# A transformer layer with routed experts: norm steps of the first half taken singly, and the work behind them two tiles later

### What is the reference?

```python
x = x + layernorm(attn(layernorm(x)))          # x: 8 x 512 x 128
x = x + layernorm(ffn(layernorm(x)))

def attn(x):                                   # per batch, 16 heads of width 8
    scores = (Q @ K.T + einsum('bhid,ijd->bhij', Q, rel_emb)) / sqrt(8)
    return (softmax(scores) @ V) @ Wo.T + bo

def ffn(x):
    cw = gate(x)     # softmax(x @ gw + gb); 4 of 8 groups by their best two, 4 of 32 experts
    y = sum(cw[:, e] * ((silu(x @ w1[e] + b1[e]) * (x @ w3[e] + b3[e])) @ w2[e] + b2[e])
            for e in range(32))                # inner width 64
    return y + (silu(x @ sw1 + sb1) * (x @ sw3 + sb3)) @ sw2 + sb2
```

### Which lines change?

VectorE takes one step of `norms(0)` per tile, instead of two, from tile 51 on (`single=51`), so its ten steps end in tile 54 instead of tile 52. Everything that follows is set two tiles later on all three engines: TensorE's transposes of the normed rows (54 to 56), ScalarE's copies out of them (54 to 56), VectorE's low part (55 to 57), the logits (56 to 58), their maximum (57 to 59), the exponentials (58 to 60) and the gate's steps, which start in tile 61 instead of 59. The gate has nine steps, one per tile up to tile 67, so the last two now run behind the loop, after the second half's reciprocals.

```diff
 AT = dict(rows=(2, 10, 22, 25), rows_out=(2, 11, 23, 26), late=14, late_out=15, values=17, values_out=18,
           out_bias=20, out_bias_out=21, mix=4,
-          sums=37, spread=40, attn_out=44, attn=45, project=47, norms=48, normedT=54, normedT_out=54, low=55,
-          logits=56, logit_max=57, gate_exp=58, gate=59)
+          sums=37, spread=40, attn_out=44, attn=45, project=47, norms=48, normedT=56, normedT_out=56, low=57,
+          logits=58, logit_max=59, gate_exp=60, gate=61, single=51)
...
-GATE_STEPS = {t: 1 for t in range(59, TILES + LAG)}
+GATE_STEPS = {t: 1 for t in range(61, TILES + LAG)}
...
                 if t >= AT["gate"]:
                     for _ in range(GATE_STEPS.get(t, 0)):
                         next(gating, None)
-                else:
+                elif t < AT["single"]:
                     for at, part in parts:
                         if t >= at:
                             next(part, None)
```

### What does the profiler show before the change?

The page is one execution under the profiler, slowest core; times in us unless marked ns, Lnnn a source line. Parts: engine busy times, 40 slices in busy tenths (PEclk is TensorE's granted clock), DMA queues, the critical chain, the costliest instruction groups (busy, mean ns, idle before and its releaser), DMA issues.

```text
span 153.6 us, 4545 instructions; the slowest of 8 cores (152.0 to 153.6 us)
## 1 busy us (share of the span) xinstructions
PE 143.5 (93%) x1762; PEld 112.6 (73%) x1762; DVE 116.7 (76%) x316; ACT 98.5 (64%) x246; POOL 63.9 (42%) x88
## 2 busy tenths in 40 slices
PE   5998999999999999999998999899999999999970
PEld 4866366666567878878765776687999799999960
DVE  2777999797975877775899779726997897787663
ACT  3338699777667877855989899715579535343310
POOL 6288479799999995399011000020110000010001
PEclk9999999999999999999999999999999999999996
DMA  3001123004687207600000000000000000001001
GB/s 93 12 16 44 55 83 92 11 0 140 152 173 237 62 4 171 124 0 4 2 4 0 0 4 2 4 4 0 0 4 2 0 0 6 0 0 38 0 0 34
DMA packets 7039, 6.07 MB, mean 40 GB/s; under 512 B 739, under 2 KB 6378, under 8 KB 7018
## 3 DMA queue, kind: packets, MB, share of 16 engines
q1 hardware_dynamic: 6640, 5.64, 14.2%
q10 hardware_dynamic: 378, 0.14, 0.3%
HBM read 5.01 MB, written 0.77 MB: 38 GB/s over the span
## 4 chain that ended last, share of the span: by engine, by line
PE 56%; issue 15%; ACT 12%; DVE 11%; POOL 4%; POOLq 1%; DVEq 0%; ACTq 0%
PE T L1121 10%; PE O L1282 8%; ACT probs L1012 8%; PE S L1255 6%; PE S L1246 5%; DVE neg_max L730 4%; PE T L1359 4%; PE S L1329 3%; PE S L1330 2%; PE S L1331 2%; POOL qp L514 2%; PE T L1137 2%; PE Y L1214 1%; DVE probsT L737 1%; PE Y L1130 1%
## 5 line engine op out<-in xcount | busy, mean ns | idle before, releaser
L730 DVE TENSOR_REDUCE neg_max<-S 128x1 f32<-128x512 f32 x64 | 41.1, 685 | 12.4 <-PE S L1255 11.9
L1012 ACT ACTIVATE probs<-S,neg_max 128x512 f32<-128x512 f32 x64 | 43.5, 691 | 2.8 <-DVE neg_max L730 2.7
L1121 PE MATMUL T<-ident,probs 128*128 128x128 f32 x256 | 33.7, 273 | 0.9 <-ACT probsT L1020 0.6
L1121 PEld LDWEIGHTS T<-ident,probs 128*128 128x128 f32 x256 | 28.6, 141 | 2.2 <-issue 0.9
L1020 ACT ACTIVATE probsT<-T 128x512 f32<-128x512 f32 x35 | 20.8, 600 | 14.0 <-PE T L1121 13.7
L485 POOL TENSOR_TENSOR stats<-stats,mhalf 128x2 f32<-128x2 f32 (+1 forms) x7 | 5.2, 746 | 56.4 <-DVE stats L619 56.4
L1075 ACT ACTIVATE act<-S,late_cols 128x256 f32<-128x256 f32 x30 | 14.2, 474 | 17.0 <-PE S L1331 16.0
L1246 PE MATMUL S<-k_stack,qc 96*32 96x512 f16 (+11 forms) x320 | 20.1, 340 | 1.1 <-ACT k_stack L1003 0.4
L737 DVE COPY probsT<-T 128x512 f32<-128x512 f32 x29 | 19.8, 682 | 1.0 <-PE T L1121 1.0
L1255 PE MATMUL S<-toep,qp 128*128 128x264 f16 (+23 forms) x128 | 18.5, 267 | 0.0
L864 DVE SCALAR_TENSOR_TENSOR h_sb<-S,late_cols,act 128x256 f32<-128x256 f32 x30 | 14.5, 484 | 5.2 <-PE O L1359 3.8
(11 more groups left out here) (214 smaller groups left out, 221.1 us busy)
## 6 DMA issues: line engine op xcount, KB each, us to landing
toep<-embedding_lines_dram SPq DMA_DIRECT2D x2, 192.0 KB
k_stack<-splits_dram SPq DMA_DIRECT2D x3, 128.0 KB, 2.5
q_stack<-splits_dram SPq DMA_DIRECT2D x3, 96.0 KB, 2.1
x_in<-in_L_attn_x SPq DMA_DIRECT2D x1, 256.0 KB, 3.3
splits_dram<-h_sb SPq DMA_DIRECT2D x1, 256.0 KB, 2.1
out_dram<-xn SPq DMA_DIRECT2D x2, 128.0 KB, 1.8
splits_dram<-act SPq DMA_DIRECT2D x1, 192.0 KB, 2.6
w<-in_L_ffn_sw SPq DMA_DIRECT2D x2, 64.0 KB, 3.0
```

Source lines behind the costliest of these rows:

```text
L730: V.tensor_reduce(neg_max[:, t:t + 1], S[t % NS][:, :], AX, ALU.max, negate=True).then_inc(s_m, 1)
L1012: A.activation(probs[:, t % NE, :], S[t % NS][:, :], ACT.Exp, bias=neg_max[:, t:t + 1], accum_out=sums[:, t:t + 1]).then_inc(s_e, 1)
L1121: last = pe.transpose(bank[:, t * P:(t + 1) * P], src[:, t, :], ident[:, :])
```

### How fast was the old version?

| | |
|---|---|
| measured time, median of 3 runs | 155.18 us (154.43 to 162.41) |
| the profiled execution's own time | 155.28 us |
| its span, slowest core | 153.6 us (the 8 cores: 152.0 to 153.6) |
| granted clock of the cores | 0.990 to 1.000 |
| TensorE matmul busy | 143.5 us, 93% |
| VectorE busy | 116.7 us, 76% |
| ScalarE busy | 98.5 us, 64% |
| GpSimd busy | 63.9 us, 42% |

### Faster or slower?

New time over old: 0.9975, so close to no change.

The kernel with the change takes 154.55 us in the median of 22 runs (154.05 to 155.05) against 154.96 us for the kernel before; the ratio is 0.9975, with a 95% interval of 0.9966 to 0.9983. That is 0.39 us less (0.0025 x 154.96), with an interval of 0.26 to 0.53 us: a small gain that is clear of noise, and far inside the 2% bound.

What follows compares the result with a forecast made beforehand. TensorE was taken as nearly the bound, held only where another engine is late. 155.18 us less the 0.62 us hold plus about 0.2 us given back made 154.8 us, range 153.7 to 155.8 us, within 2%: 0.94.

Steps and rivals of the forecast that it cites:

- The 0.62 us hold goes: TensorE before the transposes of the normed half: coming two tiles later, it finds the norm's last step done; 0.62 us won.
- that second hold: TensorE near tile 60: a marked hold of 0.21 us, listed among three that sum to at most 1.46 us.
- About 0.2 us given back: Term of the sum over the attention loop's tiles 48 to 63: about 0.2 us of the 0.62 us is lost again.
- The time of 154.8 us: Whole kernel: 155.18 - 0.62 + about 0.2 us given back, forecast as 154.8 us.
- The last transposes were to start 0.2 to 0.6 us earlier: TensorE's last transposes of probabilities: start 0.2 to 0.6 us before 97.45 us, carried to the end.
- The logits might be held some 0.15 us: VectorE's 0.99 us wait for ScalarE's half-precision copy, now before tile 58's maxima, may hold the logits, say 0.15 us.
- the strongest way to the other side: Last pair's maxima: delayed by the full 0.86 us wait, 0.62 us won, so 155.4 us; no separate chance given.
- The maxima of tile 62 start as before: VectorE's row maxima of the last pair: walking the engines forward, they start at about 94.5 us as before.
- The gate's last two steps behind the second reciprocals cost nothing: VectorE behind the second reciprocals: it has 3.9 us idle there, so the two steps are free.

### Why was the prediction right?

Stretch below is TensorE's time from half 0's projection to the last transposes of probabilities in the attention loop; a hold is idle time of over 0.15 us ahead of a group of its instructions. The stretch is 22.55 us before and 22.15 us after, nothing behind it became shorter, and its 0.40 us is the 0.39 us that the time fell by (ratio 0.9975; the medians are 154.96 and 154.55 us).

**The main cause.** The transposes of the normed half no longer stand on TensorE's path two tiles too early, where they waited 0.62 us for VectorE's last norm step; and that step no longer delays the row maxima of tile 54. Together this is worth 0.72 us, and part of it is given back because the gate's work also moves two tiles later, which costs 0.32 us. The net is 0.32 - 0.72 = -0.40 us. The gate's move was run alone on the kernel before, and the norm's part is what the rest of the change then adds; a second pair of kernels, with the gate later still, gives the norm's part independently:

| norm's steps and transposes | gate's exponentials, VectorE's gate steps from | stretch, us |
|---|---|---|
| as before | tile 58, 59 (the kernel before) | 22.55 |
| as before | tile 60, 61 | 22.87 |
| transposes two tiles later, double steps | tile 60, 61 | 22.37 |
| transposes two tiles later, single steps | tile 60, 61 (the change) | 22.15 |
| transposes two tiles later, single steps | tile 60, 63 | 22.05 |
| as before | tile 65, 66 | 22.23 |
| transposes two tiles later, single steps | tile 65, 66 | 21.51 |
| single steps alone | tile 58, 59 | 23.50 |

With the gate at tiles 60 and 61 the norm's part is worth 22.87 - 22.15 = 0.72 us, with the gate at 65 and 66 it is worth 22.23 - 21.51 = 0.72 us again. Of it the later transposes are 0.50 us and the single steps on top of them 0.22 us (22.87 to 22.37 to 22.15 us), in this order; the other way round the single steps alone are a loss (0.95 us). "The later transposes" stands for all that was shifted with them, ScalarE's copies, VectorE's low part, the logits and their maximum; these were not moved one by one.

Point by point:

- **"The 0.62 us hold goes"**: right, and too small as a term. No hold shows before the normed transposes after the change (at 86.06 us). Up to the transposes of tile 60 TensorE was 1.06 us ahead, not 0.62 us: the norm's part accounts for 0.70 us of it, and 0.36 us come from the gate's move, which takes away the 0.21 us hold at tile 59 (with the gate alone moved TensorE was 0.36 us ahead there). The prediction named that second hold but counted nothing for it.
- **"About 0.2 us given back"**: right in kind, too small in size. The hold before the last transposes grew from 0.63 to 1.30 us, 0.67 us, and just as much with the gate alone moved (1.29 us). Net of both, 1.06 - 0.67 = 0.39 us against the predicted 0.62 - 0.2 = 0.42 us: as holds the two terms were undersized by 0.44 and 0.47 us and cancel. Taken by cause, as the table has it, the errors are smaller, 0.72 us for 0.62 us and 0.32 us for 0.2 us, and cancel as well. So the closeness of the net is luck; that it would be a small gain was not.
- **The time of 154.8 us** was counted from 155.18 us, the median of three executions; over 22 the kernel before takes 154.96 us. The last transposes were to start 0.2 to 0.6 us earlier; they start 0.40 us earlier.
- **The logits might be held some 0.15 us**, as VectorE waits for ScalarE's copy: this didn't show. They start at 88.26 us with no hold marked on TensorE's multiplications.
- **The wait for the gate's exponentials, now ahead of the last maxima, as the strongest way to the other side**: the place was right, the carrier was wrong. VectorE's wait grew from 0.86 to 1.26 us, but with it taken away (gate steps from tile 63) the last maxima started 1.57 us earlier and the stretch fell by 0.10 us only. The limit is ScalarE: it runs its instructions in order and had no marked idle time from 91.72 us on, and the gate's four instructions took 0.52 us ahead of the last probabilities. With them moved behind the copy that releases the last transposes (tile 65), the stretch fell a further 0.54 us and the kernel took 154.17 us, 0.51% below before. The Trainium skill, Perfetto Trace Analysis, section "Tensor Engine Instruction (MATMUL, LD_WEIGHTS)", states that ScalarE and VectorE execute as strict FIFOs. The trace agrees: the exponentials of tile 62 started 0.16 us earlier though their maxima were 1.57 us earlier.
- **"The maxima of tile 62 start as before"**: nearly. They start 19.37 us into the stretch against 19.61 us.
- **The gate's last two steps behind the second reciprocals cost nothing**: right. From half 1's projection to the end it is 47.1 us in both kernels (one core of eight took 0.15 us more after the change), and the transposes of the gate's weights are not held.

That the single steps are the gain by themselves is refuted: alone they lengthen the hold before the normed transposes from 0.62 to 1.66 us, and the kernel took 156.10 us, 0.71% more than before.

What stays open: the late gate on the kernel before (exponentials at tile 65) shortens the stretch by 0.32 us and the mean core span by 0.21 us, while the ratio of times is 1.0004 (0.9988 to 1.0020). Part of the difference may lie behind the stretch: in its profiled execution three of the eight cores took 0.1 to 0.15 us more than the usual 47.1 us from half 1's projection to the end, and no run shows why. The start of the projection differs between cores by up to 1.55 us (73.35 to 74.90 us over the cores of the kernel before), and the time is that of the slowest core, so a few tenths of a microsecond are seen in a stretch long before they are in the time.

### What carries over to other kernels?

When a consumer engine is held for a producer, as here before the normed transposes, first try to put the consumer's instruction later, and let the producer do its recurring work first; but move only what has to move, as a chain that is shifted as a whole also shifts its tail into the last rounds, where no later round absorbs it. For each moved instruction ask which in-order queue it enters and what stands behind it: here 0.52 us on ScalarE, an engine that is 64% busy over the span, cost more than a 1.26 us wait on VectorE. For effects of a quarter of a per cent, measure from one fixed instruction to another in the trace: that distance repeated within 0.04 us over the eight cores of an execution, while the runs' times spread by 1 us.

### What did the runs show of the hardware that was not expected?

One of the two instructions that write the gate's weights took 877 ns on VectorE after the change, where 250 ns is usual; the pair took 1.04 us instead of 0.43 us. The timelines of VectorE and GpSimd after the change:

```profile
100.21 1.04 DVE L839 SCALAR_TENSOR_TENSOR cwx<-sel,gt 128x96 f32<-128x96 f32 x2
```

```profile
99.92 1.05 POOL L548 TENSOR_TENSOR recip_q<-recip_hl,eye 128x512 f16<-128x512 f16 x1 [15.99 <-DVE recip_hl L748]
```

With the last two gate steps behind the reciprocals, the pair begins while GpSimd works on the reciprocals, and the long one ends at about the time when GpSimd does (100.21 + 0.88 = 101.09 us against 99.92 + 1.05 = 100.97 us). The kernel before with the gate alone two tiles later shows it too, 879 ns, and so does the shift with double steps, 875 ns; with the gate at tile 65 the pair starts at 101.21 us, after GpSimd's end, and takes 0.43 us. The Trainium skill, SBUF — State Buffer, section "Summary: rules for kernel authors", states that an instruction of VectorE with two inputs in SBUF and one of GpSimd that reads SBUF block each other fully, the second to issue until the first is done. The trace agrees, with 0.63 us lost. It cost no time here, as TensorE asks for the weights' transposes only at 103.18 us.
